# Low-rank weights fetched as 112 and 1 rows, with the orders of all engines rewritten

**Profile.** One profiled execution on the slowest core, in us unless ns is written; L12 is line 12 of the kernel. 1 busy time (PEld: TensorE's weight loads), 2 busy tenths in 40 slices (PEclk: granted clock), 3 DMA queues, 4 the chain that ended last, 5 costly groups with the idle time before them and its releaser, 6 DMA issues.

```text
span 2362.4 us, 49108 instructions
## 1 busy us (share of the span) xinstructions
PE 2135.2 (90%) x17948; PEld 1421.8 (60%) x17948; DVE 1742.1 (74%) x4741; ACT 1339.4 (57%) x4706; POOL 787.5 (33%) x780
## 2 busy tenths in 40 slices
PE   6989999899998999989999899979999799997787
PEld 3656666466665666656665566646666466664454
DVE  4667887578875788757886688857887578875775
ACT  2246666456664665546665566645666456664664
POOL 2442333333343333333332333342333423342221
PEclk9989999999998999989999999999999999998999
DMA  6110001100011000110002000020001100011000
GB/s 218 44 32 24 28 19 45 50 28 28 24 50 45 23 24 28 50 45 25 26 24 75 16 28 28 23 72 24 28 19 51 45 28 28 24 50 40 19 19 19
DMA packets 48894, 89.66 MB, mean 38 GB/s; under 512 B 6760, under 2 KB 6760, under 8 KB 48656
## 3 DMA queue, kind: packets, MB, share of 16 engines
q1 hardware_dynamic: 37392, 68.95, 9.6%
q10 hardware_dynamic: 11264, 17.57, 2.0%
HBM read 69.68 MB, written 16.83 MB: 37 GB/s over the span
## 4 chain that ended last, share of the span: by engine, by line
PE 61%; DVE 18%; ACT 10%; issue 6%; POOL 4%; DMA 0%; SPq 0%; ACTq 0%; POOLq 0%; DVEq 0%
PE ps_m L718 9%; PE ps_o L650 7%; ACT pw L1094 7%; PE ps_t L626 5%; PE ps_s L644 5%; PE ps_m L522 4%; PE ps_m L524 4%; PE ps_m L523 4%; DVE ps_s L1633 4%; PE ps_s L602 3%; PE ps_m L700 3%; DVE css L1672 2%; DVE cm L1683 2%; PE ps_m L683 2%; PE ps_m L721 2%
## 5 line engine op out<-in xcount | busy, mean ns | idle before, releaser
L1094 ACT ACTIVATE pw<-ps_s,wmax 128x128 f32<-128x128 f32 x1024 | 358.9, 379 | 247.8 <-DVE wmax L1638 247.5
L522 PE MATMUL ps_m<-w_hi,h_hi 128*128 128x512 f32 x740 | 355.0, 480 | 5.4 <-DVE h_lo L1764 2.8
L1104 ACT ACTIVATE pw<-pw,wden 128x128 f32<-128x128 f32 x1024 | 312.6, 390 | 28.8 <-DVE wden L1648 27.9
L524 PE MATMUL ps_m<-w_hi,h_lo 128*128 128x512 f32 x740 | 294.6, 398 | 0.0
L523 PE MATMUL ps_m<-w_lo,h_hi 128*128 128x512 f32 x740 | 294.3, 398 | 0.0
L683 PE MATMUL ps_m<-wo_s,aT 128*128 128x512 f32 x512 | 266.3, 639 | 10.7 <-ACT v_s L1059 7.2
L718 PE MATMUL ps_m<-wbt_s,h2T 128*128 128x512 f32 x512 | 248.1, 602 | 0.0
L1659 DVE COPY_PREDICATED pT<-keep_prev,ps_t 128x512 f32<-128x512 uint32 x224 | 165.0, 737 | 100.6 <-PE ps_t L626 98.4
L1094 ACT ACTIVATION_READ_ACCUMULATOR pw<-ps_s,wmax 128x1 f32 x1024 | 224.8, 220 | 0.0
L1346 POOL TENSOR_TENSOR css<-css,cm 128x256 f32<-128x256 f32 (+7 forms) x128 | 113.9, 911 | 297.1 <-DVE cm L1685 297.1
L1128 ACT ACTIVATE pT<-ps_s 80x512 f32<-80x512 f32 (+6 forms) x224 | 132.3, 590 | 105.4 <-PE ps_s L644 92.4
(11 more groups left out here) (207 smaller groups left out, 4289.6 us busy)
## 6 DMA issues: line engine op xcount, KB each, us to landing
xa<-x_in SPq DMA_DIRECT2D x65, 256.0 KB, 3.1
xc<-x_in SPq DMA_DIRECT2D x64, 256.0 KB, 2.7
out<-t ACTq DMA_DIRECT2D x64, 256.0 KB, 2.1
wo_s<-wo_in SPq DMA_DIRECT2D x8, 1024.0 KB, 5.3
wbt_s<-wbt_in SPq DMA_DIRECT2D x8, 1024.0 KB
gbc<-gate_rows SPq DMA_DIRECT2D x24, 256.0 KB, 4.9
pw<-wmod_in SPq DMA_DIRECT2D x3, 1024.0 KB, 8.5
pT<-wmod_in SPq DMA_DIRECT2D x3, 1024.0 KB, 8.1
```

What stands on the lines that cost most here:

```text
L522: pe_.matmul(ps[:], h_hi[:, c, :], w_hi[:, col, c, :], start=(c == 0), stop=False)
L524: mm = pe_.matmul(ps[:], h_lo[:, c, :], w_hi[:, col, c, :], start=False, stop=(c == NC - 1))
L1094: ins = act.activation(pw[:, hw, :], ps_w[:, j, i, 1, :], ACT.Exp, bias=wmax[:, hw:hw + 1], accum_out=wden[:, 0, hw:hw + 1])
L1104: act.activation(pw[:, hw, :], pw[:, hw, :], ACT.Copy, scale=wden[:, 2, hw:hw + 1]).then_inc(wn_ok, 1)
```

**Old kernel.**

| | before |
|---|---|
| median of 3 runs (lowest to highest) | 2366.31 us (2365.74 to 2366.59) |
| profiled execution, its own time | 2364.62 us |
| its span | 2362.4 us |
| TensorE (PE) busy | 2135.2 us, 90% |
| VectorE (DVE) busy | 1742.1 us, 74% |
| ScalarE (ACT) busy | 1339.4 us, 57% |
| GpSimd (POOL) busy | 787.5 us, 33% |
| chain that ended last, by engine | PE 61%, DVE 18%, ACT 10%, issue 6%, POOL 4% |
| granted clock of TensorE, mean | 0.972 |
| fetch of `wo_s`, 1024 KB, issue to landing | 5.3 us |

**Task.**

```python
h = layernorm(x) * (1 + ca) + sa
# attention over three sets of keys: compressed blocks of 16 tokens,
# 2 selected blocks of 8 keys, and a causal window of 128 keys
q, k, v = rope(h @ Wq), rope(h @ Wk), h @ Wv
out = g[0] * out_comp + g[1] * out_sel + g[2] * out_win   # g = softmax(h @ Wg + bg)
x = x + ga * (out @ Wo + bo)
h = layernorm(x) * (1 + cb) + sb
base   = h @ base_W.T + base_b
shared = (h @ shared_A.T) @ shared_B.T
routed = sum over the top 2 of 6 experts of w_e * ((h @ A_e.T) @ B_e.T)
x = x + gb * (base + shared + routed)
```

**Change tried.** The fetch of `wb_s` becomes two transfers, of the rows 0 to 111 (NZ is 112) and of row 112, and the semaphore's target rises from 32 to 48 for each batch. The written orders change on all engines in all parts: first slot, middle slots, turn, head, and the last batch's. On GpSimd `scale_feed` stands after the addition to Q in the first slot, where it stood ahead of it. No operation of the engines is added or left out. The diff, cut to its core:

```diff
@@ load_feed (SyncE)
                 sp.dma_start(wbt_s[:], wbt.rearrange("(c p) n -> p c n", p=P)).then_inc(d_wf, 16)
-                sp.dma_start(wb_s[:], wb).then_inc(d_wf, 16)
+                sp.dma_start(wb_s[0:NZ, :], wb[0:NZ, :]).then_inc(d_wf, 16)
+                sp.dma_start(wb_s[NZ:NZ + 1, :], wb[NZ:NZ + 1, :]).then_inc(d_wf, 16)
@@ scale_feed (GpSimd)
-                gp.wait_ge(d_wf, 32 * (b + 1))
+                gp.wait_ge(d_wf, 48 * (b + 1))
@@ first_slot (GpSimd)
                 cs_normalise(b, 0)
-                scale_feed(b)
                 residual_in(b, t)
                 rotate(seg, b, t, Ta, "Q", ra)
+                scale_feed(b)
                 cs_subtract(b, 1)
                 rotate(seg, b, t, Ta, "K", kr)
@@ first_slot (TensorE)
                 window_scores(b, 1, 0)
-                project(seg, b, t, "Q", 0, [0])
-                project(seg, b, t, "K", 1, [0])
-                project(seg, b, t, "Q", 0, [1])
+                project(seg, b, t, "Q", 0, [0, 1])
                 transpose_cs(b, 0, 0)
-                project(seg, b, t, "K", 1, [1])
-                project(seg, b, t, "Q", 0, [2, 3])
+                project(seg, b, t, "Q", 0, [2])
                 transpose_cs(b, 0, 1)
                 cs_values(b, 0, 0)
+                project(seg, b, t, "Q", 0, [3])
                 window_scores(b, 1, 1)
+                project(seg, b, t, "K", 1, [0])
                 transpose_cs(b, 0, 2)
+                project(seg, b, t, "K", 1, [1, 2, 3])
                 cs_values(b, 0, 1)
...
@@ slot (TensorE)
                 window_scores(b, s, 1)
+                project(seg, b, t, "K", 1, [0])
                 transpose_window(b, s, 0)
-                project(seg, b, t, "K", 1, [0, 1])
+                project(seg, b, t, "K", 1, [1])
...
@@ slot (ScalarE)
                 window_exp(b, s, 0)
+                cs_exps(b, s)
                 window_norm(b, s, 0)
-                cs_exps(b, s)
                 copy_qT(seg, b, t)
                 window_exp(b, s, 1)
                 h_scaled(seg, b, t, "H2T", h2T, mod_c, modc_ok, b + 1)
+                gate_exp(Ta)
+                copy_z(seg, b, t)
                 probs_copy(b, s, 0)
-                copy_z(seg, b, t)
+                router_exp(b, t)
+                window_norm(b, s, 1)
+                copy_kT(seg, b, t)
                 probs_copy(b, s, 1)
-                router_exp(b, t)
-                gate_exp(Ta)
-                copy_kT(seg, b, t)
-                window_norm(b, s, 1)
...
```

More of the change, by code:

```diff
@@ L92 @@
 FIRST_ORDER = [("Q", 0), ("K", 1), ("QT", 0), ("G", 1), ("Y", 0), ("KT", 0),
-               ("H2T", 1), ("Z", 1), ("F", 0), ("ZT", 1), ("V", 1), ("HT", 0)]
+               ("H2T", 0), ("Z", 1), ("F", 0), ("ZT", 1), ("V", 1), ("HT", 0)]
 SLOT_ORDER = [("Y", 1), ("Q", 0), ("K", 1), ("QT", 0), ("G", 0), ("H2T", 0),
               ("Z", 1), ("F", 0), ("KT", 1), ("ZT", 1), ("V", 1), ("HT", 0)]
[L96 to L102, removed]
+TURN_ORDER = [("Q", 0), ("Y", 1), ("K", 0), ("QT", 1), ("KT", 0), ("V", 1),
+              ("H2T", 0), ("G", 1), ("Z", 0), ("F", 0), ("ZT", 1), ("HT", 1)]
+HEAD_ORDER = [("Q", 0), ("K", 1), ("G", 2), ("V", 0), ("HT", 2), ("QT", 1),
+              ("KT", 2)]
+END_FIRST_ORDER = [("Y", 0), ("H2T", 1), ("Z", 0), ("F", 1), ("ZT", 0)]
+END_SLOT_ORDER = [("Y", 1), ("H2T", 1), ("Z", 0), ("F", 1), ("ZT", 0)]
+LAST_ORDER = [("Y", 1), ("H2T", 1), ("Z", 1), ("F", 0), ("ZT", 1)]
 C2_UNITS = ("Y", "H2T", "Z", "F", "ZT")
@@ L754, in first_slot @@
                 transpose_rot(seg, b, t, Ta, "KT", kr, 2)
+                transpose_window(b, 1, 2)
                 transpose_cs(b, 1, 1)
-                transpose_window(b, 1, 2)
-                transpose_h2(seg, b, t)
                 cs_values(b, 1, 0)
                 window_values(b, 1, 1)
+                transpose_cs(b, 1, 2)
+                transpose_h2(seg, b, t)
                 cs_values(b, 1, 1)
-                transpose_cs(b, 1, 2)
+                window_values(b, 1, 2)
                 transpose_window(b, 1, 3)
+                transpose_cs(b, 1, 3)
                 lora_down(seg, b, t)
-                transpose_cs(b, 1, 3)
-                feed(seg, b, t, [0, 1])
-                window_values(b, 1, 2)
+                feed(seg, b, t, [0, 1, 2])
                 cs_values(b, 1, 2)
@@ L769, in first_slot @@
                 cs_values(b, 1, 3)
-                feed(seg, b, t, [2])
                 transpose_z(seg, b, t)
-                feed(seg, b, t, [3, NC])
-                project(seg, b, t, "V", 2, [0, 1, 2])
+                feed(seg, b, t, [3])
+                project(seg, b, t, "V", 2, [0])
+                feed(seg, b, t, [NC])
+                project(seg, b, t, "V", 2, [1, 2])
                 transpose_h(seg, b, t + 1, Ta + 1)
@@ L796, in slot @@
                 lora_down(seg, b, t)
+                feed(seg, b, t, [0, 1])
+                transpose_rot(seg, b, t, Ta, "KT", kr, 2)
+                feed(seg, b, t, [2, 3])
                 transpose_cs(b, s, 1)
-                feed(seg, b, t, [0])
-                transpose_rot(seg, b, t, Ta, "KT", kr, 2)
+                transpose_z(seg, b, t)
+                transpose_window(b, s, 2)
                 cs_values(b, s, 0)
@@ L803, in slot @@
                 transpose_cs(b, s, 2)
-                feed(seg, b, t, [1, 2, 3])
-                transpose_z(seg, b, t)
-                transpose_window(b, s, 2)
+                feed(seg, b, t, [NC])
+                project(seg, b, t, "V", 2, [0])
                 transpose_cs(b, s, 3)
-                feed(seg, b, t, [NC])
-                project(seg, b, t, "V", 2, [0, 1, 2])
+                transpose_window(b, s, 3)
                 transpose_h(seg, b, t + 1, Ta + 1)
-                transpose_window(b, s, 3)
-                project(seg, b, t, "V", 2, [3])
+                project(seg, b, t, "V", 2, [1, 2, 3])
                 window_values(b, s, 2)
@@ L833, in turn @@
                 window_scores(ba, 0, 0)
-                if c2:
-                    output(seg, b, t, [0, 1])
                 project(seg, b, t, "Q", 0, [0, 1, 2, 3])
                 if c2:
-                    output(seg, b, t, [2])
+                    output(seg, b, t, [0, 1, 2])
                 window_scores(ba, 0, 1)
+                project(seg, b, t, "K", 1, [0])
                 if c2:
                     output(seg, b, t, [3])
-                project(seg, b, t, "K", 1, [0])
                 transpose_window(ba, 0, 0)
-                project(seg, b, t, "K", 1, [1, 2, 3])
+                project(seg, b, t, "K", 1, [1, 2])
+                transpose_window(ba, 0, 1)
                 transpose_rot(seg, b, t, Ta, "QT", ra, 1)
-                transpose_window(ba, 0, 1)
+                project(seg, b, t, "K", 1, [3])
+                window_values(ba, 0, 0)
                 compress(seg, b, ba, [0, 1])
-                transpose_window(ba, 0, 2)
                 transpose_rot(seg, b, t, Ta, "KT", kr, 2)
[L850 to L854, removed]
+                project(seg, b, t, "V", 2, [0, 1])
                 if c2:
                     transpose_h2(seg, b, t)
+                project(seg, b, t, "V", 2, [2])
+                transpose_window(ba, 0, 2)
                 project(seg, b, t, "V", 2, [3])
                 importance(ba)
-                transpose_window(ba, 0, 3)
+                gate_logits(seg, b, t, [0, 1, 2, 3])
                 if c2:
@@ L862, in turn @@
                 spread_positions(ba)
-                gate_logits(seg, b, t, [0, 1])
+                transpose_window(ba, 0, 3)
                 if c2:
                     feed(seg, b, t, [0])
[L866 to L870, removed]
+                compress(seg, b, ba, [2, 3])
+                window_values(ba, 0, 1)
                 select_values(ba)
                 if c2:
-                    feed(seg, b, t, [3])
+                    feed(seg, b, t, [1])
+                cs_scores(ba, 0)
+                if c2:
                     transpose_z(seg, b, t)
+                    feed(seg, b, t, [2])
                 transpose_h(seg, b, t + 1, Ta + 1)
                 if c2:
-                    feed(seg, b, t, [NC])
-                cs_scores(ba, 0)
+                    feed(seg, b, t, [3, NC])
+                window_values(ba, 0, 2)
                 window_values(ba, 0, 3)
@@ L884, in head @@
                 mod_part(t)
-                project(seg, b, t, "Q", 0, [0, 1, 2])
+                project(seg, b, t, "Q", 0, [0, 1])
                 project(seg, b, t, "K", 1, [0])
-                project(seg, b, t, "Q", 0, [3])
+                project(seg, b, t, "Q", 0, [2, 3])
+                project(seg, b, t, "K", 1, [1])
                 gate_logits(seg, b, t, [0, 1, 2, 3])
-                project(seg, b, t, "K", 1, [1, 2, 3])
+                project(seg, b, t, "K", 1, [2, 3])
                 project(seg, b, t, "V", 2, [0])
@@ L899, in end_first @@
                 window_scores(b, 1, 0)
```

(146 more changed lines are left out.)

13 lines of the change are left out of this document (3 added, 10 removed).

**Effect.** Change in run time: -3.8%.

The kernel after takes 2276.52 us in the median of 4 runs (2267.98 to 2278.64), against 2366.08 us in the median of 4 runs (2365.74 to 2366.59) before: 89.6 us less, a ratio of 0.9615 with a 95% interval of 0.959 to 0.9639. The profiled execution of after was the fastest of its four, with a span of 2265.8 us, so the two traces differ by 96.6 us, 7 us more than the medians.

What follows compares the result with a forecast made beforehand. It took TensorE as nearly always busy in middle slots but idle in first slots behind the late low-rank weights' fetch. Gains of 42 + 18 + 4 = 64 us gave 2302 us, range 2278 to 2326.

Steps and rivals of the forecast that it cites:

- main wait: First slots of six batches: TensorE's 42.1 us idle ahead of the transposes of Q, behind the low-rank weights' fetch, goes.
- The spread fetch would land in about 5 us, ahead of need: First slot of each batch: the low-rank weights' 112 rows spread over the engines and land in about 5 us.
- 42 us of waiting and 18 us of clock in six first slots, 60 us: First slots: TensorE's 42 us wait goes; of about 5 us lost to the clock, 3 us counted for six batches, 18 us.
- 4 us in the last batch, whose scaling stands behind the same fetch: Last batch: its scaling stands behind the low-rank weights' fetch too, which gives some 4 us.
- Nothing for the middle slots, and no term for the turn: Middle slots: K chunk can cover a 0.55 us wait (23.0 us over 42), but ScalarE normalises later; nothing counted.
- the 64 us of the sum: Whole kernel: 42 us of waiting, 18 us of clock and 4 us in the last batch, so 2302 us.
- The way to the other side, middle slots and turns 1.5 us slower each: Middle slots and turns: 1.5 us more each, some 48 times, 72 us, 2374 us; slower by over 0.2% had chance 0.07.

**Why the prediction was right in its main wait and short in its sum.**

The main cause of the 89.6 us is a wait that the kernel no longer has. The low-rank weights were fetched as 113 rows, and the transfer landed 15.05 us after its issue. GpSimd, which works in order, waited 8.1 us for it with the addition to Q standing behind, and TensorE waited 7.3 us for that addition; in six batches this came to 42.1 us of TensorE's time. With the fetch split into 112 and 1 rows and nothing else changed the kernel took 2305.0 us, 62 us less. With every new order and the fetch of 113 rows it took 2303.9 us, 27 us more than the kernel after. With the fetch of 113 rows and the old orders, but GpSimd's scaling of the weights put behind the addition to Q, it took 2315.6 us, 51.6 less: that takes TensorE out of the same wait by another way, so the two gains don't add up.

Point by point:

- **The spread fetch would land in about 5 us, ahead of need.** Right in kind, a little short in size: where GpSimd had to wait for it, it landed 6.5 to 6.8 us after the issue. Some 10 us behind the issue of the 113 rows, with the large transfers done, the DMA engines were busy for 0.07 of their time at 25 GB/s, about one of 16; in the kernel after nothing was left to move 8 us behind the issue. The two edited places of the split changed this and nothing else, so it is the shape of the transfer that made it late; no other number of rows was run. The Trainium skill, page "DMA: Bandwidth & Descriptors", section "Why a DMA increments its semaphore by 16 and not by 1", states the rule: the number of engines is the largest one up to 16 that divides the size of the slowest dimension of both sides. By that rule 113, a prime, gives one engine and 112 gives sixteen; this case's traces agree, with the share of 0.07 and the landing at 15.05 us against 6.8 us.
- **42 us of waiting and 18 us of clock in six first slots, 60 us.** Nearly right: with the split alone these slots were 59.1 us shorter, 42.1 of waiting and 17.0 more, and in the kernel after 67.5 us. The clock's share was real: behind the idle time TensorE was granted 0.62 for 10.2 us, which is 3.9 us of full-speed work a batch, the whole slot was granted 0.90 over 50.1 us, and in the kernel after the same slot was granted 0.96 over 39.4 us and those of the third and fourth batch 1.00. That the 17.0 us are the clock's alone is not shown.
- **4 us in the last batch, whose scaling stands behind the same fetch.** Wrong: it took 224.2 us before and 224.6 after. GpSimd's wait for the fetch did shrink there, from 6.6 us to 1.2, but in the kernel before no wait of TensorE in the last batch was for GpSimd, so nothing seems to have hung on it. With the split alone that wait was gone and the last batch took 227.0 us, no less than before, though at a lower granted clock (0.86 against 0.90). The new orders moved other waits there. TensorE's wait for the normalised input of the feed part fell from 24.2 us to 4.3, but other waits took its place, as the rows at the end of this part show.
- **Nothing for the middle slots, and no term for the turn.** This is the step that failed. I set TensorE's 0.55 us wait for the normalised probabilities against ScalarE's later normalising and called it even. In slots 2 to 6 of the second batch that wait fell from 2.6 us to 0.2, and those five slots took 162.2 us in place of 163.2; over seven batches slots 2 to 6 gave 7.2 us, and the same 7.2 us with the split and the middle slots' orders alone. The turn had no term in the sum; with slot 7 it gave 14.7 us, and the start of the kernel 6.2. These three make 28.1 us that the sum lacked. With the 64 us of the sum, 7.5 us more than forecast in the six first slots, 1.3 us in that of the first batch, and less the 4.4 us by which the last batch missed, they give 96.5 of the 96.6 us between the traces. The medians differ by 89.6, since the trace of the kernel after is of its fastest run; which stretch was longer in the other runs is not known.
- **The way to the other side, middle slots and turns 1.5 us slower each.** Did not come: both were faster.

The turn's gain hangs on the fetch. With the turn's new orders alone in the old kernel the time did not move (2367.8 us): slot 7 and the turn were 4.5 us shorter in seven batches and the first slots 7.6 us longer, since GpSimd only came sooner to a fetch that landed no sooner (15.1 us after its issue): it waited 11.0 us in place of 8.1, and TensorE 10.1 in place of 7.3. With the split and the new middle slots beside them, seven stretches of slot 7 and turn were 15 us shorter than with the split alone, and the kernel took 2292.9 us; even then the scaling waited 2.7 us for its weights, and TensorE 1.9 us behind it, 11.2 us in six batches. The last 16 us, to 2276.5, came with the new first slot, start and last batch; those 11.2 us of waiting are gone there. How the rest divides among the single edits of the first slot stays open.

TensorE's waits in the last batch of the kernel before (engine, line and releaser: us in total, times, longest):

```profile
PE ps_m L692 <- DVE xc L1570: 24.2, 7, 3.7
PE ps_s L613 <- ACT pw L1094: 5.7, 1, 5.7
PE ps_m L700 <- ACT h2T L1044: 5.0, 5, 2.2
```

and of the kernel after:

```profile
PE ps_s L614 <- ACT pw L1093: 14.7, 6, 2.7
PE ps_m L701 <- ACT h2T L1043: 12.3, 7, 1.9
PE ps_m L693 <- DVE xc L1569: 4.3, 2, 3.2
...
PE ps_t L645 <- POOL csp L1353: 3.0, 1, 3.0
```

There is no next batch to project for, and TensorE stands idle for a fifth of this stretch: busy for 176.0 us of some 224 in both kernels, at a granted clock of 0.90 in both. The 20 us taken from one wait came back as 9.0 us more for the exponentials of the window scores, 7.3 us more for the scaled input of the feed part and 3.0 us for the compressed probabilities, 19 us in all.

**What to carry to other kernels.**

Look at how long each small transfer takes from issue to landing beside the large ones: 226 KB that land in 15 us beside 1024 KB in 5.3 are a sign of a transfer that isn't spread, and a transfer of 113 rows could be cut into 112 and 1 so that nearly all of it is. Where an engine works in order, put what others wait for ahead of what waits for a transfer. A gain ahead of a fixed landing is only lent until that landing comes earlier, so mend the landing first and judge new orders after it.

**What the runs showed of the hardware that was not expected.**

The wait behind the late landing cost more than itself: after 7.3 us without work TensorE ran at 1.2 GHz for some 7.7 us of the next 10.2 us (granted 0.62), which is 3.9 us of work lost, about half of what the idle time itself costs. The times of the kernels also scatter differently: before lay within 3.6 us in 13 runs, while after spread over 10.7 us and the split with new slots and turn over 11.3 us in four runs each. Why the tighter kernels scatter more was not found. The last batch was granted 0.90 in the traces of before and after and 0.85 or 0.86 in those of the six kernels between them, where the last batch took 2.4 to 6.6 us longer, though five of the six had the last batch's old orders. What lowered the clock there was not found.
